# Zeroing the decays below the diagonal: from a mask product on TensorE to a select on GpSimd, in a gated delta-rule layer with a mixture of experts

## The chip, the cores and the metric

One Trainium2 chip, all 8 of its cores. Each core runs the same program on half of one sequence's output rows. The metric is the device time in microseconds of the slowest core, as the median of several runs; lower is better. The engines are named as in the profile: PE is TensorE (PEld its weight loads), DVE is VectorE, ACT is ScalarE, POOL is GpSimd, SP is SyncE.

## What is computed

Four sequences of 1024 rows of width 256 go through a gated delta-rule attention layer (16 key heads, 32 value heads of size 128), a layer norm, a mixture of 8 experts with the top 2 chosen, and a second layer norm. The recurrence of the attention is this, cut from the reference:

```
mixed = silu(conv4(x @ W_qkv));  q, k, v = split(mixed);  beta = sigmoid(x @ W_b)
g = -exp(A_log) * softplus(x @ W_a + dt_bias)
def step(S, inp):
    qt, kt, vt, gt, bt = inp
    S = S * exp(gt)
    delta = (vt - kt @ S) * bt
    S = S + outer(kt, delta)
    return S, qt @ S
```

The kernel doesn't step row by row. It works in chunks of 128 rows. Inside a chunk it needs, for each head, a 128x128 matrix of decays: entry (j, i) is the exponential of the sum of g over the rows after j up to i, times beta of row j. For i below j the entry has to be zero. That zeroing is what the change moves.

## The kernel before, in words

**Stages.** A first function prepares tables and the transposed input (to 34 us). The attention runs from there to about 1010 us, and the experts from there to the end at 1167 us. The change touches the attention alone.

**Groups and rounds.** A group is one key head with one half of the rows: four chunks times two value heads, so 8 units of 128x128. Even groups (kind PRE) are the rows ahead of the core's own half; odd groups (kind OWN) are the core's own rows. There are 32 groups, and two of them make a round, so 16 rounds and some for filling and draining. In the middle of the attention a round takes 55.7 us, and each round repeats the one before.

**What sets the order.** Each engine's order within a round is written out by hand in `ORDER` (lines 74 to 109). An entry such as `D_1/1:1` names a part of the work (D_1), which of the two groups (1, the odd one) and how many rounds behind it runs (1). Nothing reorders it at run time: an engine runs its list, and semaphores make it wait. The same list gives the PSUM banks in turn (`bank_table`, line 168): three banks for the projections and transposes named A, one bank, `front`, for D_0, D_1, B_kk, B_qk and B_t2, two for the recurrence, two for the inverse. A part that takes over a bank waits for the reader of the bank's last use.

**The way of the decays, for one group.** GpSimd writes the g values of four units, spread over 128x1024 with a select that zeroes one triangle (`spread_decays`, L1403), first for half p = 0, then for p = 1. TensorE's `decay_sums` (L792) makes the sums in the `front` bank with three matmuls of 512 columns: first a half-precision product of the identity with `below`, a constant that is -30000 below the diagonal and 0 elsewhere (L801), then two fp32r products (L803). ScalarE's `decays` (L1055) takes the exponential of each unit with log beta as its bias (L1066, four instructions for each half) into `decay`, 128x1024 in SBUF. The exponential of -30000 and less is 0, so the lower triangle is zero. GpSimd's `last_decays` (L1410) waits for both halves and copies the last column (L1414). Later TensorE makes the products of keys with keys in `front` (`key_products`, B_kk, L812), and VectorE multiplies them with `decay` into `b_t` (`key_matrix`, L1243; the instruction stands at L1238). For odd groups the products of queries with keys follow (`query_matrix`, L1250). GpSimd sets the diagonal of `b_t` (L1418), and the inverse begins.

**What runs beside it.** VectorE's largest part is the convolution (`convolve`, L1203): for each tap one instruction of about 509 to 511 columns that reads a PSUM bank and `conv`, and in odd groups one more of 1 to 3 columns, the tail piece, that reads `tail` and `conv`, both in SBUF. L1214 (`gate`) reads `silu` and `conv`, both in SBUF. ScalarE begins a convolution at L995 and computes its tanh at L1008. On TensorE, A_p is a projection (L752), A_t a transpose (L775). In GpSimd's list the entry after D_1 of the odd group is `W_2` (L1379, the low part of the next weights) and then `B_x4` (L1434, half of the finished inverse); after D_1 of the even group comes `F_key0` (L1442).

The wait that ties the convolution to TensorE is this one, for the bank that A_p1 of the next even group takes over from A_p2 of the odd group:

```
if name[2] == "p":
    if j == QUERY and on % KINDS == PRE:
        return conv_started[j], on + 1
    return conv_done[j], counted(j, on)
```

Of the kernel before, what the change touches and what calls it, by code (L numbers as in the profile page):

```python
# [20 lines left out]
F16 = mybir.dt.float16  # L21
U32 = mybir.dt.uint32
ALU = mybir.AluOpType
ACT = mybir.ActivationFunctionType

P = 128
# [12 lines left out]
UNITS = CH * REP  # L39
HALF = UNITS // 2  # L40
# [87 lines left out]

FRONT_BANK_USES = ["D_0", "D_1", "B_kk", "B_qk", "B_t2"]
BANK_GROUPS = [(A_BANK_USES, 3), (FRONT_BANK_USES, 1), (C_BANK_USES, 2)]  # L130
BEFORE_FIRST = -30000.0


def subject(name, s):

    if name[0] in "LFO" or name in ("A_z", "W_z"):
        kind = PRE if name[0] == "L" else OWN
        head = s // 2 - 1 - kind
        h = int(name[-1]) if name[-1].isdigit() else 0
        chunk = Chunk(kind, head, 2 * (s % 2) + h)  # L140
        if not 0 <= head < HK:
            return None
        if name == "W_z" and (chunk.pair == 0 or head == HK - 1):
            return None
        return chunk
    if not 0 <= s < GROUPS:
        return None
    if s % KINDS == PRE and name in ("A_s1", "A_t1", "A_r1", "A_n1", "A_b1", "B_qk"):
        return None
    if name[0] == "W" and (s % KINDS == PRE or s // KINDS == HK - 1):  # L150
        return None
    return s
# [364 lines left out]
def build_attention(nc, x_s, w_raw, w_s, conv_w, acc, tab_g, tab_b, tab_c, norm_s, consts, first, rows_ln, d, psum):  # L517


    with ExitStack() as ctx:  # L520
        def sb(name, shape, dt):
            return ctx.enter_context(nc.sbuf_tensor("at_" + name, shape, dt))
# [3 lines left out]
        def sem(name):  # L526
            sems.append(nc.alloc_semaphore(name="at_" + name))
            return sems[-1]
# [17 lines left out]
        spread = sb("spread", [P, 2, HALF, P], F32R)  # L546
        decay = sb("decay", [P, UNITS, P], F32)[:]
        after_r = sb("after_r", [P, P], F32R)
        last_decay = sb("last_decay", [P, SLOTS, UNITS], F32)
        b_t = sb("b_t", [P, SLOTS, UNITS, P], F32)  # L550
        b_h = sb("b_h", [P, 2, UNITS, P], F16)
        below = sb("below", [P, HALF, P], F16)
        m_t = sb("m_t", [P, 2, UNITS, P], F32)
        inv = sb("inv", [P, 2, UNITS, P], F16)
        inv_h = sb("inv_h", [P, 2, UNITS, P], F16)
# [19 lines left out]
        w_hi = [sem(f"w_hi{j}") for j in range(PROJ + 1)]  # L575
        w_lo = [sem(f"w_lo{j}") for j in range(PROJ + 1)]
        w_o_loaded = [sem(f"w_o_loaded{i}") for i in range(2)]
        x_filled, after_rounded, below_made = sem("x_filled"), sem("after_rounded"), sem("below_made")


        proj_done = [sem(f"proj_done{j}") for j in range(PROJ)]
# [13 lines left out]
        g_spread = [sem(f"g_spread{p}") for p in range(2)]  # L595
        decay_sum = [sem(f"decay_sum{p}") for p in range(2)]
        decay_ready = [sem(f"decay_ready{p}") for p in range(2)]
        last_ready = sem("last_ready")
        kk_done, qk_done = sem("kk_done"), sem("qk_done")
        kk_scaled, b_ready, b_rounded, m_ready = sem("kk_scaled"), sem("b_ready"), sem("b_rounded"), sem("m_ready")  # L600
        pair_ready, pair_T_done, pair_inv = sem("pair_ready"), sem("pair_T_done"), sem("pair_inv")
# [42 lines left out]
        def reused(head):  # L644

            return CH * (head - 1)
# [75 lines left out]
        def _(pe):  # L722
            mm = nc.tensor.matmul
# [68 lines left out]
            def decay_sums(p):  # L792

                def emit(g):
                    wait(pe, g_spread[p], g + 1)
                    if g == 0:
                        wait(pe, after_rounded, 1)
                        wait(pe, below_made, 1)
                    wait_front_bank(f"D_{p}", g)
                    out = front[:].rearrange("p (u i) -> p u i", u=HALF)  # L800
                    mm(out, consts["ident_h"][:], below[:], start=True, stop=False)  # L801
                    for i in range(2):
                        last = mm(out, after_r[:], spread[:, i], start=False, stop=(i == 1))  # L803
                    last.then_inc(decay_sum[p], 1)
                return emit

# [375 lines left out]
        def _(dve):  # L1182
# [59 lines left out]

            def key_matrix(g):  # L1243
                wait(dve, kk_done, g + 1)
                wait(dve, decay_ready[0], g + 1)
                wait(dve, decay_ready[1], g + 1)
                wait(dve, bw_done[g % KINDS], reused(g // KINDS))
                scaled_products(b_t[:, g % SLOTS], front).then_inc(kk_scaled, 1)

            def query_matrix(g):  # L1250
                wait(dve, qk_done, g // KINDS + 1)
                wait(dve, decay_ready[0], g + 1)
                wait(dve, decay_ready[1], g + 1)
                wait(dve, o_done, reused(g // KINDS))
                scaled_products(m_t[:, g // KINDS % 2], front).then_inc(m_ready, 1)

# [82 lines left out]
            def add_output(on):  # L1339
                if on.m == 2 * HK - 1:  # L1340
# [5 lines left out]
                nc.vector.tensor_tensor(mine_acc, mine_acc, c_bank("O_out", on)[:], ALU.add).then_inc(acc_added, 1)  # L1346

            nc.vector.tensor_copy(after_r[:], consts["after"][:]).then_inc(after_rounded, 1)
            nc.vector.tensor_scalar(below[:], consts["after"][:].unsqueeze(1).to_broadcast([P, HALF, P]),
                                    BEFORE_FIRST, None, ALU.mult).then_inc(below_made, 1)  # L1350
            for l in range(LEVELS):

                nc.vector.tensor_copy(x_l[l][:], consts["ident_h"][:].unsqueeze(1).to_broadcast([P, UNITS, P])
# [19 lines left out]
        def _(pool):  # L1373
            power = consts["minus_half"]
            one, zero = pool.to_reg(1.0), pool.to_reg(0.0)
# [34 lines left out]
            def last_decays(g):  # L1410

                for p in range(2):
                    wait(pool, decay_ready[p], g + 1)
                nc.gpsimd.tensor_copy(last_decay[:, g % SLOTS, :], decay[:, :, P - 1]).then_inc(last_ready, 1)  # L1414

            def set_diagonal(g):
# [471 lines left out]
```

## Time and profile before

| | |
|---|---|
| median of 3 runs | 1169.38 us (1167.45 to 1170.52) |
| the profiled execution's own time | 1168.81 us |
| its span, slowest core | 1167.1 us (cores 1159.9 to 1167.1) |
| PE busy over the span | 1078.5 us, 92% |
| ACT busy | 883.2 us, 76% |
| DVE busy | 876.5 us, 75% |
| POOL busy | 635.5 us, 54% |

The span runs from the first to the last instruction of a core; the run's time has 1.7 us around it. Busy shares are means over stages that differ, so the attention is read from a stretch of one round, and each wait from the rows of that round. Starts and lengths in the rows of a timeline are in us from the span's start. Matmuls overlap, so a matmul row is longer than the step to the next start. An instruction of DVE or ACT that follows at once starts about 0.09 us before the end of the row before it.

### The profile page before, as it was taken

The numbers are of one execution on the slowest core, as the hardware profiler recorded it, in microseconds if no ns is written. First come the engines' busy times: TensorE is split into PE (matmuls) and PEld (weight loads), VectorE is DVE, ScalarE is ACT, GpSimd is POOL, SyncE is SP. The second block draws the span as 40 slices with busy tenths as digits, with TensorE's granted clock in tenths as the row PEclk, the third lists the DMA queues.
The fourth block names the chain that finished last, engine by engine and source line by source line (L and its number), as shares of the span: only waits on it lengthen the run. The fifth ranks groups of instructions, "written<-read, shape, count | busy, mean of one in ns | idle before, by whom it ended". The sixth has DMA issues, their size and how long they took to land. (4 is left out here: it accounts for less than half of the span.)

```text
span 1167.1 us, 29416 instructions; the slowest of 8 cores (1159.9 to 1167.1 us)
## 1 busy us (share of the span) xinstructions
PE 1078.5 (92%) x10292; PEld 952.8 (82%) x10292; DVE 876.5 (75%) x1944; ACT 883.2 (76%) x2373; POOL 635.5 (54%) x697
## 2 busy tenths in 40 slices
PE   3678899999999999999999999999999877599998
PEld 3456788989898989888898989898989765478887
DVE  3658788898989898989888988888898743344445
ACT  3478898989898989899998999898988733244431
POOL 3243556565656555566656565656565422467762
PEclk9889999999999999999999999999999997689999
DMA  2100000000000100000101000000000020223300
GB/s 71 46 14 6 20 2 20 20 20 20 23 26 19 25 15 25 15 24 15 24 16 29 12 27 20 20 20 19 21 2 20 11 64 1 69 95 109 108 1 19
DMA packets 38559, 33.06 MB, mean 28 GB/s; under 512 B 5264, under 2 KB 34192, under 8 KB 38416
## 3 DMA queue, kind: packets, MB, share of 16 engines
q1 hardware_dynamic: 37440, 31.08, 9.5%
q8 instruction: 87, 1.43, 0.5%
q14 instruction: 56, 0.46, 0.1%
q10 hardware_dynamic: 976, 0.10, 0.1%
HBM read 30.65 MB, written 0.52 MB: 27 GB/s over the span
## 5 line engine op out<-in xcount | busy, mean ns | idle before, releaser
L1203 DVE SCALAR_TENSOR_TENSOR at_conv<-bank,conv_w,at_conv 128x511 f32<-128x511 f32 x336 | 250.1, 744 | 11.4 <-ACT at_conv L995 5.4
L752 PE MATMUL bank<-x_s,w_s 128*128 128x512 f32 (+1 forms) x768 | 198.8, 393 | 4.0 <-DVE at_conv L1203 2.2
L752 PEld LDWEIGHTS bank<-x_s,w_s 128*128 128x128 f32 x768 | 133.7, 193 | 26.6 <-issue 3.5
L1403 POOL TENSOR_SCALAR_AFFINE_SELECT at_spread<-tab_g 128x1024 fp32r<-128x1024 f32 x64 | 76.2, 1190 | 79.6 <-PE bank L803 74.3
L1265 DVE TENSOR_TENSOR at_x_l<-bank,level_mask 128x512 f16<-128x512 f32 x128 | 88.0, 688 | 34.8 <-PE bank L842 33.7
L886 PE MATMUL bank<-at_resid_r,at_inv_t 128*128 128x128 f32 x512 | 106.4, 293 | 5.2 <-DVE at_resid_r L1294 2.7
L1418 POOL TENSOR_SCALAR_AFFINE_SELECT at_b_t<-at_b_t 128x1024 f32<-128x1024 f32 x32 | 41.2, 1287 | 125.5 <-DVE at_b_t L1238 125.5
L1442 POOL TENSOR_TENSOR at_k_dec<-at_k_tok,at_last_decay 128x256 f32<-128x256 f32 x112 | 68.6, 613 | 69.6 <-PE bank L886 69.6
L1088 ACT ACTIVATE at_inv<-bank 128x512 f16<-128x512 f32 x160 | 97.7, 610 | 10.0 <-PE bank L860 7.5
L1093 ACT ACTIVATE at_inv_h<-bank 128x512 f16<-128x512 f32 x160 | 97.7, 611 | 0.0
L995 ACT ACTIVATE at_conv<-bank,conv_w 128x512 f32<-128x512 f32 x112 | 79.6, 710 | 22.8 <-PE bank L752 17.6
L886 PEld LDWEIGHTS bank<-at_resid_r,at_inv_t 128*128 128x128 f32 x512 | 82.2, 191 | 14.8 <-DVE at_resid_r L1294 6.8
L842 PEld LDWEIGHTS bank<-at_inv,at_b_h 128*128 128x128 f16 x1536 | 62.9, 98 | 32.4 <-issue 15.3
L842 PE MATMUL bank<-at_inv,at_b_h 128*128 128x64 f16 x1536 | 78.3, 194 | 9.6 <-ACT at_inv L1079 6.2
L886 PE MATMUL bank<-at_w_val,at_b_t 128*128 128x128 f32 x512 | 82.4, 289 | 3.6 <-ACT at_w_val L1123 1.8
L854 PE MATMUL bank<-at_inv_h,at_x_l 128*128 128x64 f16 x1536 | 78.3, 194 | 5.7 <-DVE at_x_l L1265 3.9
L1303 DVE TENSOR_TENSOR at_w_val<-at_w_val,bank 128x256 f32<-128x256 f32 x128 | 53.5, 418 | 38.2 <-PE bank L886 35.4
L1582 PE MATMUL bank<-moe_xT,moe_w_s 128*128 128x512 f32 x336 | 79.3, 395 | 2.1 <-DVE moe_h_f L1681 2.1
L886 PE MATMUL bank<-at_w_val,at_k_dec 128*128 128x128 f32 x448 | 75.9, 292 | 3.9 <-DVE at_w_val L1303 1.2
L1008 ACT ACTIVATE at_silu<-at_conv 128x512 f32<-128x512 f32 x112 | 72.4, 646 | 7.9 <-DVE at_conv L1203 7.5
L1426 POOL TENSOR_TENSOR at_inv_h<-at_b_t,pair_mask 128x1024 f16<-128x1024 f32 x32 | 76.1, 2379 | 2.7
L854 PEld LDWEIGHTS bank<-at_inv_h,at_x_l 128*128 128x128 f16 x1536 | 60.1, 98 | 21.1 <-issue 8.1
(192 smaller groups left out, 3061.6 us busy)
## 6 DMA issues: line engine op xcount, KB each, us to landing
w_raw<-in_w_proj SPq DMA_DIRECT2D x60, 128.0 KB, 2.7
moe_w_raw<-in_w SPq DMA_DIRECT2D x14, 512.0 KB, 5.7
at_w_o<-in_w_out SPq DMA_DIRECT2D x16, 256.0 KB, 2.7
w_raw<-in_w_proj SPq DMA_DIRECT2D x15, 256.0 KB, 3.1
moe_wo_raw<-in_wo SPq DMA_DIRECT2D x7, 512.0 KB, 8.4
w_raw_first<-in_w SPq DMA_DIRECT2D x2, 512.0 KB, 7.6
w_raw<-in_w_proj SPq DMA_DIRECT2D x1, 768.0 KB, 4.6
pre_x_pre<-in_x SPq DMA_DIRECT2D x1, 512.0 KB, 4.2
```

The lines of the kernel that those rows point to most:

```text
L752: last = mm(a_bank(name, g)[:, 0:cols.stop - cols.start], w_s[:, a, kt, w_cols(j)], x_s[:, b, kt, cols], start=(n == 0), stop=(n == KT * 3 ...
L842: last = mm(bank_b[0][:, u * P // 2:(u + 1) * P // 2], b_h[:, g % 2, u, :], even_blocks(inv[:, g % 2, u, :], s), start=True, stop=True)
L854: last = mm(bank_b[1][:, u * P // 2:(u + 1) * P // 2], x_l[l][:, u, :], odd_blocks(inv_h[:, g % 2, u, :], s), start=True, stop=True)
L886: last = mm(c_bank(name, on)[:, h * P:(h + 1) * P], lhs_of(on, h), rhs[:, on.kind, h, :], start=True, stop=True)
L995: last = copy(conv[:, j % 2], bank[:], ACT.Copy, scale=conv_w[:, g // KINDS, tap:tap + 1])
L1088: copy(even_blocks(inv[:, g % 2], s), bank_b[0][:].rearrange(shaped, u=UNITS, s=s), ACT.Copy).then_inc(inv_ready[l].sem, 1)
L1093: copy(odd_blocks(new, s), bank_b[1][:].rearrange(shaped, u=UNITS, s=s), ACT.Copy).then_inc(inv_t_ready[l].sem, 1)
L1203: tap = nc.vector.scalar_tensor_tensor(rows, ahead, weight, rows, ALU.mult, ALU.add)
L1265: nc.vector.tensor_tensor(even_blocks(x_l[l][:], s), bank_b[0][:].rearrange("p (u k s) -> p u k s", u=UNITS, s=s), mask.to_broadcast([P, U ...
L1403: nc.gpsimd.affine_select(out=spread[:].rearrange("p q u i -> p (q u) i"), in_=parts_of.unsqueeze(2).to_broadcast([P, 2 * HALF, P]), compa ...
L1426: nc.gpsimd.tensor_tensor(inv_h[:, g % 2], b_t[:, g % SLOTS], consts["pair_mask"][:].unsqueeze(1).to_broadcast([P, UNITS, P]), ALU.mult).t ...
L1582: last = mm(psum[2 * (m % 2) + w][:], w_of(e, a, w, kt)[:, m * P:(m + 1) * P], xT[:, x, kt, :], start=(n == 0), stop=(n == 3 * KT - 1))
```

## The change

The constant `below`, its instruction on VectorE and its semaphore go. `decay_sums` starts its accumulation with the first fp32r product, so two matmuls of 512 columns are left of three. `last_decays` gets a select on GpSimd over the whole of `decay` (128x1024, in place) that writes zero below the diagonal, after both halves' exponentials and ahead of the copy of the last column; the copy waits for it. `key_matrix` and `query_matrix` wait for the select and no longer for the exponentials.

```
-        below = sb("below", [P, HALF, P], F16)
...
                     if g == 0:
                         wait(pe, after_rounded, 1)
-                        wait(pe, below_made, 1)
                     wait_front_bank(f"D_{p}", g)
                     out = front[:].rearrange("p (u i) -> p u i", u=HALF)
-                    mm(out, consts["ident_h"][:], below[:], start=True, stop=False)
                     for i in range(2):
-                        last = mm(out, after_r[:], spread[:, i], start=False, stop=(i == 1))
+                        last = mm(out, after_r[:], spread[:, i], start=(i == 0), stop=(i == 1))
...
             def key_matrix(g):
                 wait(dve, kk_done, g + 1)
-                wait(dve, decay_ready[0], g + 1)
-                wait(dve, decay_ready[1], g + 1)
+                wait(dve, decay_masked, g + 1)
...
             def query_matrix(g):
                 wait(dve, qk_done, g // KINDS + 1)
-                wait(dve, decay_ready[0], g + 1)
-                wait(dve, decay_ready[1], g + 1)
+                wait(dve, decay_masked, g + 1)
...
-            nc.vector.tensor_scalar(below[:], consts["after"][:].unsqueeze(1).to_broadcast([P, HALF, P]),
-                                    BEFORE_FIRST, None, ALU.mult).then_inc(below_made, 1)
...
                 for p in range(2):
                     wait(pool, decay_ready[p], g + 1)
+                nc.gpsimd.affine_select(out=decay, in_=decay, compare_op=ALU.is_ge, fill=zero, base=0,
+                                        pattern=[[0, UNITS], [1, P]], channel_multiplier=-1).then_inc(decay_masked, 1)
+                wait(pool, decay_masked, g + 1)
                 nc.gpsimd.tensor_copy(last_decay[:, g % SLOTS, :], decay[:, :, P - 1]).then_inc(last_ready, 1)
```

## Rows read from the trace of the kernel before

**Rows 1.** Windows, one round: length, PE, PEld, DVE, ACT, POOL busy (x), PEclk, DMA, GB/s

```profile
499.83:555.52 55.69, 55.48 (x594) 49.91 (x591) 48.96 (x111) 50.46 (x143) 33.03 (x39) 1.00 0.08 21
```

**Rows 2.** Groups by line, forms apart: the mask product, and a select of 128x1024

```profile
L801 PE MATMUL bank<-at_below,ident_h 128*128 128x512 f16 x64 | 25.8, 403 | 0.0
...
L1418 POOL TENSOR_SCALAR_AFFINE_SELECT at_b_t<-at_b_t 128x1024 f32<-128x1024 f32 x32 | 41.2, 1287 | 125.5 <-DVE at_b_t L1238 125.5
```

**Rows 3.** Timeline of PE in that round: start, length, what

```profile
505.87 0.38 PE L801 MATMUL bank<-at_below,ident_h 128*128 128x512 f16 x1
...
506.55 0.59 PE L875 MATMUL bank<-at_state,at_kT 128*128 128x256 f32 x2
...
515.52 1.64 PE L752 MATMUL bank<-x_s,w_s 128*128 128x512 f32 x6
```

**Rows 4.** Timeline of the same round: work that TensorE waits for

```profile
536.00 0.61 ACT L1088 ACTIVATE at_inv<-bank 128x512 f16<-128x512 f32 x1
...
536.67 0.41 PE L842 MATMUL bank<-at_inv,at_b_h 128*128 128x64 f16 x8
...
542.22 0.60 DVE L1333 SCALAR_TENSOR_TENSOR at_o_tok<-bank,tab_c,at_o_tok 128x128 f32<-128x128 f32 x2
...
542.96 0.67 PE L875 MATMUL bank<-at_state,at_kT 128*128 128x256 f32 x2
```

**Rows 5.** Timeline of DVE and POOL, ahead of the attention and at its start

```profile
25.69 3.63 POOL L352 TENSOR_TENSOR w_s<-w_raw,w_s 128x1536 fp32r<-128x1536 f32 x1 [17.41 <-ACT w_s L386]
26.12 3.49 DVE L463 SCALAR_TENSOR_TENSOR pre_beta_all<-pre_ba,pre_ln_big 128x256 f32<-128x256 f32 x1
29.64 0.42 DVE L464 SCALAR_TENSOR_TENSOR pre_g_all<-pre_ba,pre_ln_big 128x256 f32<-128x256 f32 x1
...
34.68 1.14 POOL L1403 TENSOR_SCALAR_AFFINE_SELECT at_spread<-tab_g 128x1024 fp32r<-128x1024 f32 x1 [5.35 <-POOLq L199]
34.78 1.31 DVE L1349 TENSOR_SCALAR at_below<-after 128x512 f16<-128x512 f32 x1
```

**Rows 6.** Timeline of the round: a convolution on DVE, a select on POOL inside it

```profile
536.05 2.31 DVE L1203 SCALAR_TENSOR_TENSOR at_conv<-bank,conv_w,at_conv 128x511 f32<-128x511 f32 x3
...
536.46 1.09 POOL L1403 TENSOR_SCALAR_AFFINE_SELECT at_spread<-tab_g 128x1024 fp32r<-128x1024 f32 x1 [2.01 <-PE bank L803]
```

**Rows 7.** Timeline of the round after D_1 of the odd group

```profile
517.35 0.19 POOL L1414 COPY at_last_decay<-at_decay 128x8 f32<-128x8 f32 x1 [0.80 <-ACT at_decay L1066]
...
518.92 0.61 POOL L1434 CAST at_inv_t<-at_inv_h 128x512 fp32r<-128x512 f16 x1 [0.69 <-ACT at_inv_h L1093]
...
517.36 0.21 DVE L1203 SCALAR_TENSOR_TENSOR at_conv<-at_tail,conv_w,at_conv 128x3 f32<-128x3 f32 x1
...
518.67 0.21 DVE L1203 SCALAR_TENSOR_TENSOR at_conv<-at_tail,conv_w,at_conv 128x1 f32<-128x1 f32 x1
...
520.54 0.61 DVE L1333 SCALAR_TENSOR_TENSOR at_o_tok<-bank,tab_c,at_o_tok 128x128 f32<-128x128 f32 x2
...
521.59 1.23 DVE L1238 TENSOR_TENSOR at_b_t<-bank,at_decay 128x1024 f32<-128x1024 f32 x1
522.73 0.68 DVE L1214 SCALAR_TENSOR_TENSOR at_silu<-at_silu,at_conv 128x512 f32<-128x512 f32 x1
...
517.87 0.81 PE L752 MATMUL bank<-x_s,w_s 128*128 128x4 f32 x6
...
523.61 0.62 PE L775 MATMUL bank<-ident,at_silu 128*128 128x128 f32 x4
```

**Rows 8.** Timeline of the round after D_1 of the even group

```profile
544.22 0.19 POOL L1414 COPY at_last_decay<-at_decay 128x8 f32<-128x8 f32 x1 [1.94 <-ACT at_decay L1066]
...
544.70 1.28 DVE L1214 SCALAR_TENSOR_TENSOR at_silu<-at_silu,at_conv 128x512 f32<-128x512 f32 x2
...
549.75 0.42 ACT L1115 ACTIVATE at_resid_r<-at_resid 128x256 fp32r<-128x256 f32 x1 [0.53 <-DVE at_resid L1284]
...
550.55 0.42 PE L886 MATMUL bank<-at_resid_r,at_inv_t 128*128 128x128 f32 x2
```

More of the change, by code:

```diff
@@ L130 @@
 BANK_GROUPS = [(A_BANK_USES, 3), (FRONT_BANK_USES, 1), (C_BANK_USES, 2)]
-BEFORE_FIRST = -30000.0
 def subject(name, s):
@@ L551, in build_attention @@
         b_h = sb("b_h", [P, 2, UNITS, P], F16)
-        below = sb("below", [P, HALF, P], F16)
         m_t = sb("m_t", [P, 2, UNITS, P], F32)
@@ L577, in build_attention @@
         w_o_loaded = [sem(f"w_o_loaded{i}") for i in range(2)]
-        x_filled, after_rounded, below_made = sem("x_filled"), sem("after_rounded"), sem("below_made")
+        x_filled, after_rounded = sem("x_filled"), sem("after_rounded")
         proj_done = [sem(f"proj_done{j}") for j in range(PROJ)]
@@ L597, in build_attention @@
         decay_ready = [sem(f"decay_ready{p}") for p in range(2)]
-        last_ready = sem("last_ready")
+        decay_masked, last_ready = sem("decay_masked"), sem("last_ready")
         kk_done, qk_done = sem("kk_done"), sem("qk_done")
@@ L797, in emit @@
                         wait(pe, after_rounded, 1)
-                        wait(pe, below_made, 1)
                     wait_front_bank(f"D_{p}", g)
                     out = front[:].rearrange("p (u i) -> p u i", u=HALF)
-                    mm(out, consts["ident_h"][:], below[:], start=True, stop=False)
                     for i in range(2):
-                        last = mm(out, after_r[:], spread[:, i], start=False, stop=(i == 1))
+                        last = mm(out, after_r[:], spread[:, i], start=(i == 0), stop=(i == 1))
                     last.then_inc(decay_sum[p], 1)
@@ L1244, in key_matrix @@
                 wait(dve, kk_done, g + 1)
-                wait(dve, decay_ready[0], g + 1)
-                wait(dve, decay_ready[1], g + 1)
+                wait(dve, decay_masked, g + 1)
                 wait(dve, bw_done[g % KINDS], reused(g // KINDS))
@@ L1251, in query_matrix @@
                 wait(dve, qk_done, g // KINDS + 1)
-                wait(dve, decay_ready[0], g + 1)
-                wait(dve, decay_ready[1], g + 1)
+                wait(dve, decay_masked, g + 1)
                 wait(dve, o_done, reused(g // KINDS))
@@ L1348, in _ @@
             nc.vector.tensor_copy(after_r[:], consts["after"][:]).then_inc(after_rounded, 1)
-            nc.vector.tensor_scalar(below[:], consts["after"][:].unsqueeze(1).to_broadcast([P, HALF, P]),
-                                    BEFORE_FIRST, None, ALU.mult).then_inc(below_made, 1)
             for l in range(LEVELS):
@@ L1413, in last_decays @@
                     wait(pool, decay_ready[p], g + 1)
+                nc.gpsimd.affine_select(out=decay, in_=decay, compare_op=ALU.is_ge, fill=zero, base=0,
+                                        pattern=[[0, UNITS], [1, P]], channel_multiplier=-1).then_inc(decay_masked, 1)
+                wait(pool, decay_masked, g + 1)
                 nc.gpsimd.tensor_copy(last_decay[:, g % SLOTS, :], decay[:, :, P - 1]).then_inc(last_ready, 1)
```

## The prediction

> **What bounds the kernel now.** I read the granted clock and busy times by stretch first. In the middle of the attention one round takes 55.7 us, TensorE is busy for 55.48 us of it at a granted clock of 1.00 (the 2.4 GHz level), ScalarE for 50.46, VectorE for 48.96 and GpSimd for 33.03 [rows 1]. The reader should see two things: TensorE has hardly a hole, and VectorE and ScalarE at about 90% are close behind, so a delay there of a microsecond has no room to vanish. A matmul's row is longer than its step, so a full TensorE is not one that never waits. I then read the timeline of each engine over that round, which repeats itself 14 times; two further rounds fill the pipeline.
>
> At two places of the round TensorE goes on at the moment another engine lets it: ScalarE's L1088 starts at 536.00 and ends at 536.61, and TensorE's L842 starts at 536.67; VectorE's pair L1333 ends at 542.82 and TensorE's L875 starts at 542.96 [rows 4]. What TensorE saves just ahead of these is spent waiting.
>
> **What the change removes.** The 64 mask products, 403 ns each by the group [rows 2]. Their price is the step, not the length. At 505.87 the three matmuls of D_0 take 0.68 us to the next start at 506.55; fp32r matmuls of the same width take 1.64 us for six with their end, so at most 0.27 each [rows 3]. So a mask product costs between 0.68 - 2 x 0.27 = 0.14 and 0.68 / 3 = 0.23 us. I take 0.15, near the lower end, since the first fp32r product then has to load its weights where the mask product now hides them. Four times a round this is removed; it counts fully only at 505.87. The D_0 at 535.52 runs into the wait at 536.67, the D_1 at 539.00 into that at 542.96 [rows 4], and the one at 514.14 into the new wait below. So 14 x 0.15 = 2.1 us come off; all 64 at 0.19, the middle, would be 12.2.
>
> The Trainium skill, page "TensorE: Matmul & The Clock Gate", section "Back-to-back issue gap", gives 512 columns on their own N/2.4 + 2.5 ns, some 216 ns; by that the 64 would be worth 13.8 us if TensorE alone set the pace. The rows bound one product at 0.14 to 0.23.
>
> The instruction on VectorE that makes `below`, 1.31 us at 34.78 [rows 5], goes too. VectorE waits for ScalarE right after the fills that follow it, so I cost this at nothing.
>
> **What it adds: the wait.** One select of 128x1024 for each group, 32 in all. The nearest rows are GpSimd's other selects of this size: 1.09 us at 536.46 [rows 6], 1.29 us as the mean of L1418, which also works in place [rows 2]. It starts where the copy starts now, 517.35 and 544.22, and its reader on VectorE, L1238, starts at 521.59 [rows 7], 4.2 us later, held by other work; in the other 31 groups there are 4.0 us or more. So the wait itself is hidden. Queued behind the select on GpSimd are the copy, W_2 and B_x4; B_x4 waits until 518.92 anyway [rows 7] and would end near 520.0 in place of 519.5, ahead of the products that read it. In the even group F_key0 waits for TensorE after the copy. Neither is an end-setter. SP's queue is not passed.
>
> **What it adds: the ports.** This is the step that decides. At 26.12 VectorE's L463 starts 0.43 us after GpSimd's L352, and takes 3.49 us; the same operation on the same shape, L464, takes 0.42 with GpSimd idle. L463 ends at 29.61, 0.29 us after L352's end at 29.32 [rows 5]. So it was held until GpSimd had finished, and of its 0.42 us the first 0.13 had run before it was held. Both of its inputs lie in SBUF. A select does the same: L1349, 0.10 us behind a spread select, takes 1.31 us and ends 0.27 us after that select [rows 5]. VectorE's instructions with one input in PSUM are not held: three taps take 2.31 us around a select of 1.09 us [rows 6], 0.77 each, as elsewhere.
>
> The Trainium skill, page "SBUF — State Buffer", section "Who interferes with whom", says that a VectorE instruction with two SBUF inputs contends with a GpSimd instruction that reads SBUF, and that the loser blocks fully. The trace agrees, 3.49 against 0.42 us.
>
> So I looked for VectorE instructions with two SBUF inputs where the selects would run. In the old timeline such ones never start well inside a long GpSimd instruction of the regular rounds. The new select breaks that in both groups.
>
> *Odd group.* The copy starts at 517.35 and a tail piece (`tail` and `conv`, both SBUF) at 517.36 [rows 7]; in 14 of the 16 odd groups they lie 0.00 to 0.02 us apart, the copy first. The tail would reach for SBUF 0.13 us after its start, at 517.49, when a select begun at 517.35 has run for 0.14. Held until 517.35 + 1.09 = 518.44, it is 0.95 us late. TensorE needs this convolution's end for the bank of A_p1 at 517.87 [rows 7] and would wait some 0.7 us. VectorE's queue moves as a whole: the next tail goes from 518.67 to 519.62, into B_x4 at about 519.4 to 520.0, some 0.2 us more. L1333 at 520.54, L1238 and L1214 follow. L1214's output is what TensorE's transpose takes: 523.41 to 523.61 [rows 7]. A small gap on VectorE ahead of L1333 gives back up to 0.2. So between 0.75 and 1.15 us at the transpose; I take 1.0, and 14 x 1.0 = 14.0 us.
>
> *Even group.* The select runs from 544.22 to about 545.31, and L1214 (`silu` and `conv`) starts at 544.70 [rows 8], would reach SBUF at 544.83 and be held for 0.48 us. VectorE's queue passes this on to ScalarE's L1115, which already waits for VectorE at 549.75 and ends at 550.17; TensorE needs it at 550.55 [rows 8]. 0.38 of the 0.48 us are free, so 0.1 us, and 14 x 0.1 = 1.4 us.
>
> **The sum.** -2.1 + 14.0 + 1.4 = +13.3 us on the profiled execution's own 1168.81 us, 1182.1. The median of the runs stands 0.6 us above this execution, inside their scatter. I predict 1182.
>
> **Rivals.** (a) *The tail gets ahead.* Of 0.14 us against an unknown time until the select takes hold, no row shows which wins. If VectorE's tail at 517.36 goes first, the select waits a moment, and the convolution's later tails meet W_2 or B_x4: 0.3 to 0.6 us a round in place of 1.0. That is 14 x (0.3 + 0.1 - 0.15) = 3.5 to 14 x 0.55 = 7.7 us, 1172.3 to 1176.5. For it speaks that the copy at the same place delays the tail by nothing [rows 7]; against it, the copy reads 8 columns and the select 1024.
>
> (b) *Faster: VectorE is not held by this select.* TensorE's saving is then all that is left. It needs the tail and L1214 to pass a select that both reads and writes `decay`. Then 514.14 counts as well, as ScalarE's start of the next convolution follows TensorE there: 14 x 0.3 = 4.2 us, 1164.6, with 1156.6 if all 64 count. Rows 5 speak against it. It decides once less than 0.15 us a round is lost.
>
> (c) *The two cancel*, a loss of 0.05 to 0.35 us a round against the saved 0.15: 1167 to 1172.
>
> (d) *The select comes too late.* It would have to last over 4 us, against 1.1 to 1.5. Each further microsecond would cost up to 32 us. I give it no more than 0.02.
>
> That the change does not do what it says is no case here: the select zeroes what the mask product zeroed, and the unmasked sums below the diagonal are 0, so the exponentials stay finite.
>
> **How the numbers follow.** Forecast 0.53, (a) 0.23, (b) 0.14, (c) 0.08, (d) 0.02. Faster or slower counts from 0.3%, 3.5 us, about what a measurement of this kernel can tell from no change. Slower: 0.53, two thirds of (a) and (d), 0.71. The same: the rest of (a) and (c), 0.15. Faster: 0.14. The forecast's own range is 1177 to 1188, 14 rounds at 0.6 (0.75 - 0.15) to 1.37 (1.15, and about half of the even group's 0.48 felt). The range down to 1167 takes in (a), (c) and the small end of (b).
>
> **What would show it.** In the profile after: a tail piece of L1203 of about 1.1 us right beside each odd group's select, and an L1214 of about 1.15 us beside each even group's; TensorE waiting at the 128x4 product of A_p1; a round of 56.6 to 56.8 us; D's three matmuls at 0.68 us turned into two at about 0.53. Wrong would be tails of 0.21 us throughout (then (b)), or selects stretched in place of tails (then (a)).

## The result, and the profile after

The changed kernel takes 1195.76 us (median of 4 runs, 1194.40 to 1197.15) beside 1169.44 us for the kernel before (4 runs, 1167.45 to 1170.52): a ratio of 1.0224, 95% interval 1.021 to 1.0238. It is slower by 26.3 us. The sign was forecast, the size was not: the sum gave +13.3 us, and 1195.76 lies outside the range. The profiled execution took 1195.45 us, with a span of 1193.7 us. The chip has a slower state, into which some of the later runs fell; medians and ratios here and below are of the other runs alone. Line numbers are 3 to 9 lower after the change: the gate L1214 is now L1209, the tail pieces L1203 are L1198, the spread select L1403 is L1394; the new select is L1405.

The page of the changed kernel: busy time by engine, then groups of instructions (busy, mean ns of one | idle of the engine just before, what ended it).

```profile
PE 1085.0 (91%) x10228; PEld 949.8 (80%) x10228; DVE 906.4 (76%) x1943; ACT 882.5 (74%) x2373; POOL 679.2 (57%) x729
...
L749 PE MATMUL bank<-x_s,w_s 128*128 128x512 f32 (+1 forms) x768 | 200.8, 396 | 11.7 <-DVE at_conv L1198 9.9
...
L1209 DVE SCALAR_TENSOR_TENSOR at_silu<-at_silu,at_conv 128x512 f32<-128x512 f32 x112 | 94.8, 857 | 0.9 <-ACT at_silu L1003 0.9
...
L772 PE MATMUL bank<-ident,at_silu 128*128 128x128 f32 x448 | 70.7, 281 | 13.4 <-DVE at_silu L1209 13.4
```

TensorE has 64 instructions less, and the kernel is slower. VectorE has one instruction less and is busy for 906.4 us in place of 876.5. So a net 29.9 us were added to instructions that the change did not touch, which is about what the kernel lost. Two waits of TensorE grew: the one on a convolution (L749) from 4.0 us on the old page to 11.7, the one on a gate (L772) from 4.3 us (L775 before) to 13.4.

The views of the tail pieces and of the gates by tile, before and after: count, shortest/median/longest in ns.

```profile
L1203 DVE SCALAR_TENSOR_TENSOR at_conv<-at_tail,conv_w,at_conv x192: 205/210/249, 53.9 to 910.7; 128x1 f32<-128x1 f32 x64, 128x2 f32<-128x2 f32 x64, 128x3 f32<-128x3 f32 x64
...
L1214 DVE SCALAR_TENSOR_TENSOR at_silu<-at_silu,at_conv x112: 678/684/714, 42.7 to 924.1; 128x512 f32<-128x512 f32 x112
```

```profile
L1198 DVE SCALAR_TENSOR_TENSOR at_conv<-at_tail,conv_w,at_conv x192: 203/209/1015, 53.2 to 936.4; 128x1 f32<-128x1 f32 x64, 128x2 f32<-128x2 f32 x64, 128x3 f32<-128x3 f32 x64
...
L1209 DVE SCALAR_TENSOR_TENSOR at_silu<-at_silu,at_conv x112: 671/686/1608, 43.2 to 950.6; 128x512 f32<-128x512 f32 x112
```

The medians are the same; the longest ones are not. Before, none is held by more than 0.04 us. After, 41 of the tail pieces and 30 of the gates are held by over 0.06 us, which makes 14.0 and 19.2 us in all.

The window of one round of the changed kernel, in the columns of [rows 1]:

```profile
799.25:856.85 57.60, 55.92 (x592) 49.70 (x589) 51.03 (x111) 50.47 (x143) 35.79 (x41) 1.00 0.07 20
```

A round takes 57.60 us in place of 55.69, at the same granted clock of 1.00 (the 2.4 GHz level). VectorE's 111 instructions take 51.03 us in place of 48.96.

The timeline of the changed kernel in the round of [rows 1] (it begins at 511.12 with L822, TensorE's transposes B_t2 of the odd group; the old one begins with the same work, L827, at 499.77), and of the even group one round on:

```profile
517.21 0.70 PE L798 MATMUL bank<-at_spread,at_after_r 128*128 128x512 f32 x2
...
517.75 0.59 PE L870 MATMUL bank<-at_state,at_kT 128*128 128x256 f32 x2
517.99 1.10 POOL L1394 TENSOR_SCALAR_AFFINE_SELECT at_spread<-tab_g 128x1024 fp32r<-128x1024 f32 x1
518.02 1.61 DVE L1209 SCALAR_TENSOR_TENSOR at_silu<-at_silu,at_conv 128x512 f32<-128x512 f32 x1
...
519.68 0.66 PE L772 MATMUL bank<-ident,at_silu 128*128 128x128 f32 x4 [0.68 <-DVE at_silu L1209]
...
527.98 0.61 POOL L1436 TENSOR_TENSOR at_k_dec<-at_k_tok,at_last_decay 128x256 f32<-128x256 f32 x1 [2.56 <-PE bank L881]
528.00 0.61 DVE L1198 SCALAR_TENSOR_TENSOR at_conv<-at_tail,conv_w,at_conv 128x1 f32<-128x1 f32 x1
...
529.48 1.09 POOL L1405 TENSOR_SCALAR_AFFINE_SELECT at_decay<-at_decay 128x1024 f32<-128x1024 f32 x1 [0.89 <-ACT at_decay L1061]
529.98 0.60 DVE L1198 SCALAR_TENSOR_TENSOR at_conv<-at_tail,conv_w,at_conv 128x3 f32<-128x3 f32 x1
...
530.73 0.80 PE L749 MATMUL bank<-x_s,w_s 128*128 128x4 f32 x6 [0.58 <-DVE at_conv L1198]
...
531.46 0.62 POOL L1428 CAST at_inv_t<-at_inv_h 128x512 fp32r<-128x512 f16 x1
531.68 0.41 DVE L1198 SCALAR_TENSOR_TENSOR at_conv<-at_tail,conv_w,at_conv 128x1 f32<-128x1 f32 x1
...
614.75 1.09 POOL L1405 TENSOR_SCALAR_AFFINE_SELECT at_decay<-at_decay 128x1024 f32<-128x1024 f32 x1 [1.96 <-ACT at_decay L1061]
...
615.40 1.58 DVE L1209 SCALAR_TENSOR_TENSOR at_silu<-at_silu,at_conv 128x512 f32<-128x512 f32 x2
```

Read each VectorE row with the GpSimd row above it. The gate at 518.02 starts 0.03 us behind the spread select, and takes 1.61 us, 0.92 more than its usual 0.69: the select ends at 519.09 and the gate at 519.63; TensorE's transpose waits 0.68 us for it. This is the piece that the prediction did not have. Further down three tail pieces are held, by 0.40, 0.40 and 0.20 us, behind three different GpSimd instructions, and L749 waits 0.58 us. In the even group the first of two gates is held: 1.58 us for both in place of 1.28 [rows 8].

Why did that gate not wait before? The timeline of the kernel before at the same place:

```profile
505.89 0.82 PE L803 MATMUL bank<-at_spread,at_after_r 128*128 128x512 f32 x2
...
506.67 0.68 DVE L1214 SCALAR_TENSOR_TENSOR at_silu<-at_silu,at_conv 128x512 f32<-128x512 f32 x1
506.79 1.53 POOL L1403 TENSOR_SCALAR_AFFINE_SELECT at_spread<-tab_g 128x1024 fp32r<-128x1024 f32 x1 [0.28 <-PE bank L803]
```

The spread select waited for TensorE's D_0 (the bracket names L803), came 0.12 us behind the gate, and it was GpSimd that was held: 1.53 us in place of 1.09 [rows 6]. D_0 with two products ends 0.14 us sooner. That turns 0.12 behind into 0.03 ahead, and the loser changes sides; this is called the flip below.

### The profile page after: what moved, and what is told of

The parts are those of the page before. It is cut to its first block and busy times, and to the rows that moved or that the text cites. A ratio compares the mean times of both kernels' runs of the same rounds, so it can differ in the third digit from the quotient of the medians.

```text
span 1193.7 us, 29276 instructions; the slowest of 8 cores (1187.2 to 1193.7 us)
## 1 busy us (share of the span) xinstructions
PE 1085.0 (91%) x10228; PEld 949.8 (80%) x10228; DVE 906.4 (76%) x1943; ACT 882.5 (74%) x2373; POOL 679.2 (57%) x729
## 5 line engine op out<-in xcount | busy, mean ns | idle before, releaser
L1198 DVE SCALAR_TENSOR_TENSOR at_conv<-bank,conv_w,at_conv 128x511 f32<-128x511 f32 x336 | 249.4, 742 | 10.9 <-ACT at_conv L990 4.8
L749 PE MATMUL bank<-x_s,w_s 128*128 128x512 f32 (+1 forms) x768 | 200.8, 396 | 11.7 <-DVE at_conv L1198 9.9
L749 PEld LDWEIGHTS bank<-x_s,w_s 128*128 128x128 f32 x768 | 134.7, 194 | 37.1 <-issue 13.7
L881 PE MATMUL bank<-at_resid_r,at_inv_t 128*128 128x128 f32 x512 | 107.2, 295 | 5.8 <-DVE at_resid_r L1287 2.7
L1394 POOL TENSOR_SCALAR_AFFINE_SELECT at_spread<-tab_g 128x1024 fp32r<-128x1024 f32 x64 | 70.1, 1095 | 71.7 <-PE bank L798 64.5
L1436 POOL TENSOR_TENSOR at_k_dec<-at_k_tok,at_last_decay 128x256 f32<-128x256 f32 x112 | 78.7, 703 | 54.8 <-PE bank L881 52.9
L881 PEld LDWEIGHTS bank<-at_resid_r,at_inv_t 128*128 128x128 f32 x512 | 82.8, 193 | 18.0 <-DVE at_resid_r L1287 7.0
L1209 DVE SCALAR_TENSOR_TENSOR at_silu<-at_silu,at_conv 128x512 f32<-128x512 f32 x112 | 94.8, 857 | 0.9 <-ACT at_silu L1003 0.9
L881 PE MATMUL bank<-at_w_val,at_b_t 128*128 128x128 f32 x512 | 83.3, 291 | 3.6 <-ACT at_w_val L1118 1.8
L772 PE MATMUL bank<-ident,at_silu 128*128 128x128 f32 x448 | 70.7, 281 | 13.4 <-DVE at_silu L1209 13.4
L881 PE MATMUL bank<-at_w_val,at_k_dec 128*128 128x128 f32 x448 | 76.4, 294 | 3.8 <-DVE at_w_val L1296 1.2
L870 PE MATMUL bank<-at_state,at_kT 128*128 128x256 f32 x224 | 72.6, 406 | 6.8 <-DVE at_o_tok L1326 3.8
```

Source lines behind the costliest of these rows:

```text
L749: last = mm(a_bank(name, g)[:, 0:cols.stop - cols.start], w_s[:, a, kt, w_cols(j)], x_s[:, b, kt, cols], start=(n == 0), stop=(n == KT * 3 ...
L881: last = mm(c_bank(name, on)[:, h * P:(h + 1) * P], lhs_of(on, h), rhs[:, on.kind, h, :], start=True, stop=True)
L1198: tap = nc.vector.scalar_tensor_tensor(rows, ahead, weight, rows, ALU.mult, ALU.add)
L1209: nc.vector.scalar_tensor_tensor(silu[:, j % 2], silu[:, j % 2], 1.0, conv[:, j % 2], ALU.add, ALU.mult).then_inc(silu_done[j], 1)
L1436: nc.gpsimd.tensor_tensor(k_dec[:, on.kind], k_tok[:, on.slot, on.c:on.c + 1, :].to_broadcast([P, REP, P]), decays.unsqueeze(2).to_broadca ...
```

## The experiments

The theory after the result: all of the loss comes from VectorE instructions with two SBUF operands that are held behind GpSimd instructions, and about half of it, 14 rounds of nearly 1 us, is the gate of the flip, which the *removed* product causes. Rivals: the removal is harmless and the select costs twice what was forecast; or GpSimd's queue is the cost, whatever its instructions read.

The experiments ran on two chips on which the kernel before takes 1183 us, so they are compared by their ratio to it. The changed kernel itself was not run there; its ratio is that of the result. In the table a round is the median of the regular ones on core 6, from the start of L827 (or its counterpart) of the odd group to the next; "held" is what gates and tail pieces take beyond 0.684 and 0.21 us, summed over that core's rows; DVE busy is from each run's page.

| run | ratio, 95% interval | round, us | gates held | tail pieces held | DVE busy, us |
|---|---|---|---|---|---|
| before | 1 | 55.76 | 0 | 0 | 876.5 |
| after | 1.0224 (1.021 to 1.0238) | 57.58 | 30: 19.2 us | 41: 14.0 us | 906.4 |
| e1, removal alone | 1.0139 (1.0122 to 1.0156) | 57.05 | 15: 13.9 | 28: 8.4 | 896.3 |
| e2, select alone | 1.0138 (1.0121 to 1.0154) | 56.94 | 16: 7.7 | 29: 15.2 | 898.2 |
| e3, gate first | 1.0090 (1.0074 to 1.0107) | 56.65 | 15: 5.4 | 41: 14.1 | 892.5 |
| e4, mask back in one D_0 | 1.0112 (1.0095 to 1.0129) | 56.79 | 15: 5.4 | 40: 14.2 | 894.9 |
| e5, odd select moved | 0.9996 (0.9987 to 1.0005) | 55.82 | 15: 5.3 | 0 | 879.2 |
| e6, even select moved too | 1.0022 (1.0009 to 1.0034) | 55.92 | 0 | 1: 0.3 | 874.5 |
| e7, removal, kept apart | 1.0004 (0.9994 to 1.0013) | 55.89 | 0 | 0 | 874.6 |
| e8, fill in place of select | no interval | 55.94 | 0 | 16: 5.9 | 881.2 |
| e9, e7 with the split moved | 0.9955 (0.9942 to 0.9969) | 55.54 | 0 | 0 | 874.4 |
| e10, selects in gaps | 0.9964 (0.995 to 0.9977) | 55.55 | 0 | 1: 0.1 | 874.4 |
| e11, the waits alone | 0.9996 (0.9983 to 1.0008) | 55.76 | 0 | 0 | 876.4 |

**e1: only the removal.** From the kernel before; no select, so the zeroing below the diagonal is left out.

```
-                    mm(out, consts["ident_h"][:], below[:], start=True, stop=False)
-                        last = mm(out, after_r[:], spread[:, i], start=False, stop=(i == 1))
+                        last = mm(out, after_r[:], spread[:, i], start=(i == 0), stop=(i == 1))
```

> Only the mask product goes; there is no select, so the zeroing below the diagonal is left out. Theory (a shorter D_0 lets GpSimd's spread select for the second half, L1403, overtake VectorE's gate L1214, which is then held for some 0.9 us in each of 14 rounds): slower than before although work went, by 14 x (0.84 + 0.14 - 0.11 - up to 0.15) = 10 to 12 us, 1179 to 1182 us. Rival (what TensorE saves is a small gain and all the loss is the new select's): 1165 to 1167 us, and the gate at 0.68 us.

Measured: 1199.38 us on its chip, ratio 1.0139. On the scale of 1169.4 that is +16 us. Taking work away from TensorE, and adding none, makes the kernel slower. Its timeline has the same flip of the gate, and a second one that the theory had not named; so it came out above the 10 to 12 us that the gate alone was to cost. The two engines' timelines of e1, and the second place in the kernel before:

```profile
744.43 1.10 POOL L1402 TENSOR_SCALAR_AFFINE_SELECT at_spread<-tab_g 128x1024 fp32r<-128x1024 f32 x1
744.46 1.61 DVE L1213 SCALAR_TENSOR_TENSOR at_silu<-at_silu,at_conv 128x512 f32<-128x512 f32 x1
...
754.42 0.61 POOL L1441 TENSOR_TENSOR at_k_dec<-at_k_tok,at_last_decay 128x256 f32<-128x256 f32 x1 [2.56 <-PE bank L885]
754.45 0.60 DVE L1202 SCALAR_TENSOR_TENSOR at_conv<-at_tail,conv_w,at_conv 128x1 f32<-128x1 f32 x1
```

```profile
515.78 0.21 DVE L1203 SCALAR_TENSOR_TENSOR at_conv<-at_tail,conv_w,at_conv 128x1 f32<-128x1 f32 x1
...
515.94 0.61 POOL L1442 TENSOR_TENSOR at_k_dec<-at_k_tok,at_last_decay 128x256 f32<-128x256 f32 x1 [2.35 <-PE bank L886]
```

The history key product (`k_dec`), which TensorE releases, is 0.03 us ahead of a tail piece; in the kernel before it starts 0.16 us behind it and holds nothing.

**e2: only the select.** The mask product stays, the select and its wait are added.

```
+                nc.gpsimd.affine_select(out=decay, in_=decay, compare_op=ALU.is_ge, fill=zero, base=0,
...
-                wait(dve, decay_ready[0], g + 1)
-                wait(dve, decay_ready[1], g + 1)
+                wait(dve, decay_masked, g + 1)
```

> The mask product stays and the select is added, so the zeroing is done twice. Theory (the select's own holds, some 1.0 us in the odd block and 0.2 in the even one): 14 x 1.2 = 17 us, 1186 us, with the gate after D_0 of the odd group at 0.68 us. Rival (the select is covered and the whole loss comes from TensorE's earlier end): 1169 us. Rival (all the loss is the select's): 1195 us.

Measured: ratio 1.0138, +16 us: the forecast's own mechanism without the removal, at 1.18 us a round. The two parts each cost 16 us alone and 26 together: in e2 the select holds a tail piece by 0.88 us, while in the changed kernel that piece starts later, behind the one that `k_dec` holds, and loses only 0.40 to the select.

**e3: the gate first.** The changed kernel, with one wait more on GpSimd.

```
+                    if p == 1 and g % KINDS == OWN:
+                        wait(pool, silu_done[QUERY], counted(QUERY, g))
```

> The changed kernel, with the spread select of the odd group's second half waiting for the query gate on VectorE. Theory: the hold of 0.92 us goes, the rest stays: 14 x 0.98 = 14 us off 1195.8, 1182 us. Rival (the gate's hold is a symptom and not on the path): 1195 us or more, as one more wait is added.

Measured: ratio 1.0090, so 0.0134 less than the changed kernel, or 15.7 us. An engine that is made to *wait* makes the kernel faster. A round went from 57.58 to 56.65 us, by 0.93, the hold of the gate; 14 rounds of it are 13.0 us, and the rest lies within the two intervals.

**e4: the mask product back in the odd groups' D_0**, 16 of 64.

```
+                    masked = p == 0 and g % KINDS == OWN
+                    if masked:
+                        mm(out, consts["ident_h"][:], below[:], start=True, stop=False)
```

> The changed kernel with the mask product back in D_0 of the odd groups alone, 16 of the 64. Theory: TensorE has 0.11 to 0.15 us more work a round and the kernel gets faster, as the spread select starts behind the gate again: 1195.8 - 14 x (0.98 - 0.13) = 1184 us. Rival (TensorE's work is what counts): 1197 us.

Measured: ratio 1.0112, 0.0112 less than the changed kernel, 13 us. Sixteen products that are pure extra work on TensorE give 13 us back. Timelines of DVE and POOL at the gate, first e4, then e3:

```profile
739.45 0.68 DVE L1216 SCALAR_TENSOR_TENSOR at_silu<-at_silu,at_conv 128x512 f32<-128x512 f32 x1
...
739.56 1.52 POOL L1403 TENSOR_SCALAR_AFFINE_SELECT at_spread<-tab_g 128x1024 fp32r<-128x1024 f32 x1 [0.28 <-PE bank L805]
```

```profile
738.80 0.68 DVE L1209 SCALAR_TENSOR_TENSOR at_silu<-at_silu,at_conv 128x512 f32<-128x512 f32 x1
...
739.62 1.10 POOL L1396 TENSOR_SCALAR_AFFINE_SELECT at_spread<-tab_g 128x1024 fp32r<-128x1024 f32 x1 [0.99 <-DVE at_silu L1209]
```

In both the gate goes first and takes 0.68 us. In e4 it is ahead by 0.11 us, as before the change; in e3 GpSimd waits for it by order.

**e8: does GpSimd have to read?** The kernel before, with a fill of a scratch tile at the place of e2's select; later steps wait for it in the same way.

```
+                nc.gpsimd.memset(scratch[:], 0.0).then_inc(decay_masked, 1)
+                wait(pool, decay_masked, g + 1)
```

> The kernel before (mask product kept) with a GpSimd fill of a 128x1024 scratch tile, which writes SBUF and reads nothing, at the place where the kernel with both has the select; the later steps wait for it as they do for the select. Theory (a VectorE instruction with two SBUF operands is held by a GpSimd instruction that reads SBUF): no tail piece is held by it, ratio 1.000 to 1.003. Rival (the cost comes of what queues behind the new instruction on GpSimd, or of any GpSimd instruction at that place): ratio near 1.0138, as with the select.

No interval could be given for its time: two executions count, the profiled one with 1186.58 us and one with 1183.18, beside a median of 1183.1 for the kernel before. The verdict rests on the timelines of DVE and POOL, here e2 and then e8, at the same place:

```profile
754.00 1.10 DVE L1203 SCALAR_TENSOR_TENSOR at_conv<-at_tail,conv_w,at_conv 128x3 f32<-128x3 f32 x1
...
754.00 1.09 POOL L1412 TENSOR_SCALAR_AFFINE_SELECT at_decay<-at_decay 128x1024 f32<-128x1024 f32 x1 [0.80 <-ACT at_decay L1066]
```

```profile
743.11 0.21 DVE L1204 SCALAR_TENSOR_TENSOR at_conv<-at_tail,conv_w,at_conv 128x3 f32<-128x3 f32 x1
...
743.09 0.95 POOL L1413 MEMSET at_scratch<- 128x1024 f32 x1 [0.77 <-ACT at_decay L1067]
```

A tail piece that starts with the select takes 1.10 us; one that starts 0.02 us behind the fill takes 0.21. The fill is nearly as long and stands in the same queue; it reads nothing from SBUF. In each of the 32 groups a gate or a tail piece runs beside a fill, and none is held: the longest take 0.69 and 0.22 us. A round of e8 is 0.18 us longer than one before. Nearly all holds in its trace are by the weight split queued after the fill, which is pushed onto the next tail piece and holds it by 0.37 us; that these are the whole 0.18 was not tested. So the rival of the queue is worth at most a sixth of the select's 1.18.

The Trainium skill, page "SBUF — State Buffer", section "Who interferes with whom", says the same of a VectorE instruction with two SBUF inputs: it contends with a GpSimd instruction that reads SBUF and not with one that only writes. The same section of the Trainium skill adds that the order of issue decides who blocks; the rows agree, the gate being held by 0.92 us when 0.03 behind, and the spread select by 0.44 when 0.12 behind.

**e5: the odd group's collisions taken out.** The changed kernel with e3's wait. The select becomes an entry of its own in GpSimd's list (M_d); in odd groups it stands behind the copy and waits for the sixth tail piece, and the weight split W_2 goes behind it. The history key product waits for the third tail piece.

```
-... L_key0/0:0 D_1/1:1 W_2/1:1 B_x4/0:1 B_kk/1:1
+... L_key0/0:0 D_1/1:1 B_x4/0:1 M_d/1:1 W_2/1:1 B_kk/1:1
...
+                if g % KINDS == OWN:
+                    wait(pool, last_ready, g + 1)
+                    wait(pool, conv_done[VAL1], counted(VAL1, g))
...
+                if on.kind == PRE and on.c == 0:
+                    wait(pool, conv_done[VAL0], counted(VAL0, on.g + 1))
```

> The kernel after with its GpSimd work kept away from VectorE's tail pieces and gates in the odd groups: the second spread select waits for the query gate, the first history key product for the third tail piece, the new select for the sixth, and the weight split goes behind it; the even groups are left as they are. Theory (all that the change costs is VectorE's two-SBUF instructions held by GpSimd): the 0.93 us of the gate and the 1.0 us of the odd block go, the even block's 0.2 us stays, and the three D stages of the odd half give back 0.28 us, so a round stands 0.1 us below to 0.1 us above that of the kernel before: ratio 0.999 to 1.002. Rival (the select itself costs, as a link ahead of the key matrix product or by its place in GpSimd's queue): the round keeps 0.3 to 1 us, ratio 1.004 to 1.013.

Measured: ratio 0.9996. The same instructions as in the changed kernel, and the 26 us are gone. What is left are the even group's gates, and a wait of 0.30 us of L1233 for the late select (800.38 in its timeline of VectorE).

**e6: the even select moved as well**, behind the key convolution's tail pieces (`wait(pool, conv_done[KEY], counted(KEY, g + 1))`).

> As the run before it, with the even group's select put behind the key convolution's three tail pieces as well, so that no gate meets it. Theory: the gate's 0.30 us hold goes, but the select then ends about 0.4 us after the time at which the key matrix product started, so that VectorE waits for it; if TensorE needs that product no sooner, 0.2 us of a round less than the run before (ratio 0.996 to 0.999), if it does, 0.2 us more (1.001 to 1.005). Rival (the even hold of 0.30 us costs nothing): the same time as the run before within 0.1%.

Measured: ratio 1.0022. The gates are free, and the key matrix product of the even group waits 0.49 us for the select instead: near the theory's second branch. The odd group's waits 0.31 us in one round and 0.59 in the next, since the select comes 0.3 us later there; why was not found. Holds had been swapped for waits.

**e7: what is the removal worth when nothing collides?** e1 with e5's waits and the weight split W_2 put behind B_kk.

```
-... L_key0/0:0 D_1/1:1 W_2/1:1 B_x4/0:1 B_kk/1:1
+... L_key0/0:0 D_1/1:1 B_x4/0:1 B_kk/1:1 W_2/1:1
```

> The kernel before without the mask product and without any select (the zeroing below the diagonal is left out), and with the same three waits on GpSimd as the two runs before, so that nothing which now comes sooner lies ahead of a gate or a tail piece. Theory: the run without mask product lost 16 us by collisions alone, so this one gains what three D stages of a round save on the path, 14 x 0.28 = 4 us, ratio 0.995 to 0.999. Rivals: all 64 savings of 0.15 us count, ratio 0.992; or removing the products is itself no gain, with ratio 1.000 or more.

Measured: ratio 1.0004, outside the theory's 0.995 to 0.999 and on the rival's side. The timeline shows that this was the experiment's own doing: W_2 stands ahead of the pair product on GpSimd, and TensorE waits for that one.

```profile
804.18 0.73 POOL L1378 TENSOR_TENSOR w_s<-w_raw,w_s 128x256 fp32r<-128x256 f32 x1
804.87 2.36 POOL L1427 TENSOR_TENSOR at_inv_h<-at_b_t,pair_mask 128x1024 f16<-128x1024 f32 x1
...
807.28 0.62 PE L826 MATMUL bank<-ident_h,at_inv_h 128*128 128x128 f16 x8 [0.25 <-POOL at_inv_h L1427]
```

**e9 and its control e11.** e9 is e7 with W_2 ahead of B_kk, waiting for the sixth tail piece; e11 is the kernel before with e9's waits and order, mask product kept.

```
-... L_key0/0:0 D_1/1:1 B_x4/0:1 B_kk/1:1 W_2/1:1
+... L_key0/0:0 D_1/1:1 B_x4/0:1 W_2/1:1 B_kk/1:1
...
+                    if j == VAL0:
+                        wait(pool, conv_done[VAL1], counted(VAL1, on))
```

> The run e7 once more (the kernel before without mask product and without select, zeroing left out, GpSimd kept away from gates and tail pieces), with the weight split put ahead of the diagonal's select instead of behind it, where it had delayed GpSimd's pair product by 0.73 us and TensorE's next step by 0.43. Theory: 0.28 us a round of what the D stages save now stays, ratio 0.995 to 0.999. Rival (removing the products is no gain, since another wait takes it up): 1.000 to 1.001 as e7.

> A control: the kernel before, mask product kept and no select, with the waits and the order on GpSimd that e9 has. Theory: no gate and no tail piece is held before, so keeping GpSimd away from them changes nothing: 0.999 to 1.001. If the added waits or the moved weight split cost something of their own, it shows here, above 1.002, and e9 has to be read against this run.

Measured: e9 0.9955, e11 0.9996. The waits by themselves change nothing; with them the removal is worth 0.22 us a round (55.76 to 55.54), 3.1 us in 14 rounds and 5.3 by the ratio. No version tried clearly gains more than this, and it lies around the price of the prediction's rival (b), 14 x 0.3 = 4.2 us.

**e10: a version that is faster than both.** The changed kernel with each select in a gap between two-operand instructions: the odd one after the third tail piece, the even one after the second gate; the key products `k_dec` wait behind tail pieces. Besides the lines below, the copy goes ahead of the select, e3's wait is in, and L_key0 moves behind B_x4.

```
+                if g % KINDS == OWN:
+                    wait(pool, conv_done[VAL0], counted(VAL0, g))
+                else:
+                    wait(pool, silu_done[VAL1], counted(VAL1, g))
...
+                if on.kind == PRE and on.c == 0:
+                    wait(pool, conv_done[VAL1], counted(VAL1, on.g + 1))
+                if on.kind == OWN and on.c == 2 and on.head + 2 < HK:
+                    wait(pool, conv_done[KEY], counted(KEY, 2 * (on.head + 2) + 1))
```

> The kernel after, with each new select put into a gap of VectorE's instructions that read two SBUF operands: the odd group's between the third and the fourth tail piece (1.2 us), the even group's between the second gate and the first tail piece (1.2 us), the copy of the last column ahead of them, the two history key products moved behind tail pieces, and the spread select behind the query gate. Theory: no gate and no tail piece is held, nor does VectorE wait for the select as it did for 0.30 us in e5; a round is 0.1 to 0.3 us below that of the kernel before: ratio 0.995 to 0.999, the only version here that is faster. Rival (the saved TensorE time is spent at the next wait on ScalarE or VectorE whatever GpSimd does): 0.999 to 1.002.

Measured: ratio 0.9964 (0.995 to 0.9977). POOL's timeline in e10, odd and even select:

```profile
792.98 1.09 POOL L1413 TENSOR_SCALAR_AFFINE_SELECT at_decay<-at_decay 128x1024 f32<-128x1024 f32 x1 [0.25 <-DVE at_conv L1198]
...
821.23 1.09 POOL L1413 TENSOR_SCALAR_AFFINE_SELECT at_decay<-at_decay 128x1024 f32<-128x1024 f32 x1 [1.87 <-DVE at_silu L1209]
```

VectorE's in e10: the tail pieces around the first, and those after the second.

```profile
792.63 0.21 DVE L1198 SCALAR_TENSOR_TENSOR at_conv<-at_tail,conv_w,at_conv 128x3 f32<-128x3 f32 x1
...
793.94 0.21 DVE L1198 SCALAR_TENSOR_TENSOR at_conv<-at_tail,conv_w,at_conv 128x1 f32<-128x1 f32 x1
...
822.19 0.21 DVE L1198 SCALAR_TENSOR_TENSOR at_conv<-at_tail,conv_w,at_conv 128x1 f32<-128x1 f32 x1
```

Each select ends 0.13 us after the next tail piece has started (794.07 against 793.94, 822.32 against 822.19), and that piece still takes 0.21: this is just the 0.13 us of running before the hold that the prediction read from [rows 5].

## Why the prediction was wrong, point by point

The steps of one round are read from the starts of the same product of TensorE in both timelines, each counted from its round's L827 or L822. L875 starts at 506.55 - 499.77 = 6.78 us before and at 517.75 - 511.12 = 6.63 after, so it stands 0.14 to 0.15 us earlier; and so on down the round.

| term | forecast, us a round | measured |
|---|---|---|
| D_0 odd, saved | -0.15 | -0.14 |
| query gate, held by the spread select | not in the sum | +0.99 |
| D_1 odd, saved | "into the new wait" | -0.19 |
| odd block, tail pieces held | +1.0 | +1.00 |
| D_0 and D_1 even, saved and lost again | 0 | -0.04 |
| even block | +0.1 | +0.24 (0.15 in other rounds) |

The measured column sums to 1.86 us of the 1.91 by which this round grew (55.75 to 57.66); times 14 rounds that is 26.0 us, against 26.3 measured. The median round grew by 1.82, as its even block costs about 0.15 and not 0.24. Without the gate the column sums to 0.87, or 12.2 us, beside the 13.3 forecast. That it comes so close is in part luck: the forecast let the new wait swallow the saving of the odd D_1, so its 1.0 us stands against -0.19 + 1.00 = 0.81 measured, and the even block made up for it.

- **The step that failed** is "it counts fully only at 505.87. ... So 14 x 0.15 = 2.1 us come off". The saving itself is there. But the prediction followed it along TensorE alone. The same D_0 releases GpSimd's spread select, which then starts ahead of a gate. The price is 0.99 us a round, 13.9 us in 14 rounds. e1 has it without any select, e3 and e4 take it away by 15.7 and 13 us.
- **A sentence that misled.** "In the old timeline such ones never start well inside a long GpSimd instruction" is true: all 304 gates and tail pieces were free. It was asked only where the *new* select would fall. How closely the old GpSimd instructions trailed was not asked: 0.12 us at the gate, 0.16 at the tail piece, and 0.14 us were being taken away from TensorE.
- **The odd block** came out at its size, 1.00, but not as one tail piece of about 1.1 us. In 12 of 16 odd groups three pieces are held, by 0.40, 0.40 and 0.20 us, and the first of them by `k_dec`, released sooner by TensorE. With the removal left out (e2) it is the one piece of 1.10 us that was forecast.
- **The even block** was sized at 0.1 us, along VectorE's queue to ScalarE's L1115 and from there to TensorE. The rows below show that path, L1115 (L1110 after), the product L914 (L909) and the L886 (L881) that needs L1115, first before and then after, in a later round:

```profile
661.31 0.42 ACT L1115 ACTIVATE at_resid_r<-at_resid 128x256 fp32r<-128x256 f32 x1 [0.41 <-DVE at_resid L1284]
...
661.68 0.61 PE L914 MATMUL bank<-at_w_val,at_m_t 128*128 128x128 f32 x4
...
662.05 0.42 PE L886 MATMUL bank<-at_resid_r,at_inv_t 128*128 128x128 f32 x2
```

```profile
620.74 0.42 ACT L1110 ACTIVATE at_resid_r<-at_resid 128x256 fp32r<-128x256 f32 x1 [0.62 <-DVE at_resid L1277]
...
620.89 0.61 PE L909 MATMUL bank<-at_w_val,at_m_t 128*128 128x128 f32 x4
...
621.41 0.41 PE L881 MATMUL bank<-at_resid_r,at_inv_t 128*128 128x128 f32 x2
```

The gate of that round is held by 0.30 us (the pair at 615.40), ScalarE waits 0.62 us in place of 0.41, and TensorE takes 0.52 us from L909 to L881 in place of 0.37. This step is 0.36 to 0.37 in the regular rounds of e6, e9 and e10, whose gates are free; it is 0.57 in e2, whose gates are held by 0.45. So the mechanism was right; the hold was 0.3 us and not 0.48, and yet 0.15 of it came through, where the forecast had 0.38 us free. The round of the table is an exception: its gate is held by only 0.06 us, that step is 0.36, and the 0.24 arises earlier (at the two L886 at 545.08 and 545.49 of the old timeline). e10 has the same 0.24 in the same round, with its gates free; what it is stays open.

- **The price of a mask product** was right: D's step fell from 0.68 to 0.54 us (517.21 to 517.75). That the savings in the even group are lost at L842 and L875 was right too: -0.19 and -0.20 us come back as +0.18 and +0.17.
- **The ports.** That these instructions are held until the GpSimd instruction ends was right, and rival (b), that they pass, did not happen. Its price did, in e9 and e10, once GpSimd was kept away. One of the rows that it drew on is weak: L1349 in [rows 5] reads a single SBUF tensor by its names, and no run shows how long it takes alone.
- The range left out a second mechanism of the same size as the first; 1188 allowed only for the forecast one at its dearest. The upper end is also added up without the saving of 0.15 us that the lower end takes off; with it, 1.15 + 0.24 - 0.15 = 1.24 us a round would have given 1186.

## What to carry to other kernels

When an engine gets faster, list whom it releases, and look in the old trace for pairs that miss each other by less than the time saved: a GpSimd instruction that trails a two-SBUF-operand VectorE instruction by 0.12 us is a loss waiting for any change that brings it forward by more. In such a kernel, order the two engines by a semaphore and give GpSimd's SBUF readers the gaps: waits and moves of this kind, which cost nothing by themselves in e11, turned +2.2% into -0.4% (e10). A count of work would have had the signs of e1 and e4 the wrong way round, and would have seen no gain in e3.

## What the runs showed of the hardware

- Who starts first holds the other, with almost no margin: 0.03 us behind, a gate takes 1.61 us in place of 0.69; 0.12 us ahead, it takes 0.68 and GpSimd's select 1.53 in place of 1.09.
- A tail piece of 1 to 3 columns, 0.21 us alone, is held as a large instruction is: to 1.10 us, and by a `k_dec` of 0.61 us to 0.61.
- A GpSimd fill of 128x1024, 0.95 us, holds none of them (e8: 0.22 us at most for a tail piece beside it, 0.69 for a gate).
- GpSimd's own small instructions stretch too when they lose: the copy of the last column takes 0.53 us beside a gate (615.90 in the changed kernel's timeline) and 0.19 alone [rows 8].
